# Attention, unit network, attention and quantised MLP in one kernel: the first softmax's shift moved to GpSimd, its row sums to VectorE

**Trace summary.** How to read it: one execution, slowest core, us unless ns; L and a number is a source line. 1 busy time by engine, 2 the same in 40 slices (tenths; PEclk the granted TensorE clock), 3 DMA queues, 4 the chain that set the end, 5 groups by cost and what they waited for, 6 DMA issues and landing times.

```text
span 179.1 us, 4360 instructions
## 1 busy us (share of the span) xinstructions
PE 167.0 (93%) x1339; PEld 126.9 (71%) x1339; DVE 150.5 (84%) x621; ACT 141.1 (79%) x342; POOL 101.0 (56%) x136
## 2 busy tenths in 40 slices
PE   6979998998999999999899997997899999999992
PEld 5749887785689686869558665396348787767792
DVE  1689999997798998998888987869899997948784
ACT  0647661679897999998999999999989987966700
POOL 2224261573055482987335457484585898798492
PEclk9999999999999999999999999999999999999999
DMA  4995000242005013031081160070013214531113
GB/s 148 303 388 180 0 0 0 58 114 70 4 0 117 0 34 91 2 89 32 0 149 32 32 144 2 7 173 2 4 33 98 45 57 90 94 62 59 59 62 120
DMA packets 16839, 13.21 MB, mean 74 GB/s; under 512 B 9520, under 2 KB 13744, under 8 KB 16816
## 3 DMA queue, kind: packets, MB, share of 16 engines
q1 hardware_dynamic: 16672, 12.92, 28.0%
q10 hardware_dynamic: 144, 0.02, 0.1%
HBM read 4.54 MB, written 2.10 MB: 37 GB/s over the span
## 4 chain that ended last, share of the span: by engine, by line
PE 42%; ACT 22%; DVE 12%; issue 10%; DMA 5%; SPq 4%; POOL 3%; DVEq 0%; ACTq 0%; POOLq 0%
ACT u L584 12%; PE ps L1681 12%; DMA spread<-sB 5%; PE ps L1448 4%; SPq L278 4%; PE ps L1633 3%; PE ps L1634 3%; PE ps L1530 2%; PE ps L1600 2%; PE ps L1537 2%; ACT pC L559 2%; PE ps L1510 2%; PE ps L1511 2%; ACT pA L549 1%; POOL rsE L386 1%
## 5 line engine op out<-in xcount | busy, mean ns | idle before, releaser
L584 ACT ACTIVATE u<-spread,b_s,cols 128x512 f32<-128x512 f32 x64 | 48.7, 808 | 1.7 <-DMA spread<-sB 1.7
L1681 PEld LDWEIGHTS ps<-wc,gel 128*128 128x128 f32 x256 | 30.5, 191 | 1.6 <-issue 0.6
L1681 PE MATMUL ps<-wc,gel 128*128 128x129 f32 x256 | 31.5, 275 | 0.0
L596 ACT ACTIVATE gel<-ps 128x512 f32<-128x512 f32 x32 | 18.3, 595 | 2.9 <-PE ps L1634 1.5
L1530 PE MATMUL ps<-u,pack 128*32 128x512 f32 x128 | 16.4, 602 | 1.1 <-ACT u L584 0.9
L364 POOL TENSOR_TENSOR aA<-pA,rsA 128x256 f32<-128x256 f32 x8 | 5.0, 624 | 21.2 <-DVE rsA L885 21.2
L601 ACT ACTIVATE sq<-gel 128x512 f32<-128x512 f32 x24 | 14.3, 629 | 1.7 <-PE ps L1642 1.6
L386 POOL TENSOR_TENSOR rsE<-vc,neg_half 128x4 f32<-128x4 f32 x8 | 9.9, 1236 | 6.2 <-DVE vc L1074 6.1
L549 ACT ACTIVATE pA<-simA,mxA 128x64 f32<-128x64 f32 x32 | 10.7, 343 | 3.1 <-DVE mxA L869 3.1
L1510 PE MATMUL ps<-w,xTA 128*128 128x128 f32 x64 | 12.8, 282 | 0.0
L1633 PE MATMUL ps<-turned,wfc_q 128*128 128x512 f16 x32 | 12.2, 382 | 0.6 <-DVE X L1082 0.5
(11 more groups left out here) (168 smaller groups left out, 466.6 us busy)
## 6 DMA issues: line engine op xcount, KB each, us to landing
spread<-sB SPq DMA_DIRECT2D x32, 128.0 KB, 2.4
X<-in_x SPq DMA_DIRECT2D x8, 256.0 KB, 6.6
out<-X SPq DMA_DIRECT2D x7, 256.0 KB, 2.2
cT<-in_ctxT SPq DMA_DIRECT2D x2, 256.0 KB, 4.6
CTX<-in_ctx SPq DMA_DIRECT2D x2, 256.0 KB, 6.0
pack<-in_pack SPq DMA_DIRECT2D x1, 384.0 KB, 6.3
wqv<-in_wqv SPq DMA_DIRECT2D x1, 256.0 KB, 5.3
wfc<-in_wfc SPq DMA_DIRECT2D x1, 256.0 KB, 6.1
```

The costliest lines, as they stand in the source:

```text
L584: act.activation(u[:, c, :], spread[g % 2][:, be, :], ACT.Relu, bias=b1_s[:, c:c + 1], scale=col(C_U1 + c)).then_inc(B["u"], 1)
L596: act.activation(gel[g % 2][:, c, :], bank((KP, KQ)[c % 2]), ACT.Gelu).then_inc(Dd["gel"], 1)
L1681: last = pe.matmul(o_pair[pair_of(g)][:, k // 2, k % 2, :], gel[g % 2][:, c, k * P:(k + 1) * P], wc[:, c, :], start=c == 0, stop=c == HC - ...
```

**Starting point.**

| what | value |
|---|---|
| time, median of 3 (lowest to highest) | 180.07 us (179.15 to 180.41) |
| profiled execution: its own time, and its span | 180.85 us, 179.1 us |
| TensorE matmul busy | 167.0 us (93%) |
| TensorE weight loads busy | 126.9 us (71%) |
| VectorE busy | 150.5 us (84%) |
| ScalarE busy | 141.1 us (79%) |
| GpSimd busy | 101.0 us (56%) |
| chain that ended last, by engine | PE 42%, ACT 22%, DVE 12%, issue 10%, DMA 5%, SPq 4%, POOL 3% |

**Computes.**

```python
def _layernorm(x, axis):                      # (x - mean) / sqrt(var + 1e-5)
...
    def _L0_xattn_ref(encoder_hc, decoder_hq, w_sim, b_sim, W_qv, b_qv):
        Sim = (encoder_hc @ w1)[:, :, None] + (decoder_hq @ w2)[:, None, :] + jnp.einsum('bid,bjd->bij', encoder_hc * w3, decoder_hq) + b_sim[0]
        A = jax.nn.softmax(Sim, axis=2)
        hq_hat = jnp.einsum('bij,bjd->bid', A, decoder_hq)
        Batt = jax.nn.softmax(jnp.max(Sim, axis=2), axis=1)
        hc_bar = jnp.einsum('bi,bid->bd', Batt, encoder_hc)[:, None, :]
        hc_hat = jnp.broadcast_to(hc_bar, encoder_hc.shape)
        feats = jnp.concatenate([encoder_hc, hq_hat, encoder_hc * hq_hat, encoder_hc * hc_hat], axis=-1)
        return feats @ W_qv + b_qv
...
    x = x + _L0_xattn_ref(_layernorm(x, axis=-1), ctx_1024, ...)                # A
    x = x + _L0_ffn_ref(_layernorm(x, axis=-1), ...)      # B: s = x@Win+bin; h = relu(s*W1+b1); g = sum(h*W2)+b2; g@Wout+bout
    x = x + _L1_xattn_ref(_layernorm(x, axis=-1), ctx_1024, ctx_1024, ...)      # C: softmax(qk/sqrt(H)) v
    x = x + _L1_ffn_ref(_layernorm(x, axis=-1), ...)      # D, E: gelu(x@Wq_fc), layernorm, @Wq_proj, ternary weights
    return x
```

**Patch.** In stage A, GpSimd adds the negated row maximum to the scores in place (one operation over 128x256 a group). ScalarE then takes all exponentials of a group in one activation without bias or sum. VectorE sums the rows of the result before it takes the reciprocals. The loads of the keys and of the second group of x come earlier against wqv and pack1, some stores and transposing transfers change places, and the order of calls on GpSimd, ScalarE, VectorE and TensorE is new throughout. Apart from the functions shown, no operation differs. The diff, cut:

```diff
@@ -192,7 +192,7 @@
             return {n: sem(f"{chain}_{n}") for n in names.split()}
 
         A = stage_sems("A", "bn mv ve rstd xn xT_mm xT s_mm sim mx mxT_mm m4 m4d gm_mm gmax msh eb hc_mm esum erec hc w14 "
-                            "p rs a aT_mm aT hq_mm prod out_mm x")
+                            "p shifted sums rs a aT_mm aT hq_mm prod out_mm x")
         B = stage_sems("B", "bn mv ve rstd xn xT_mm xT s_mm s u sum acc xb out_mm x")
         C = stage_sems("C", "bn mv ve rstd xT_mm xT s_mm mx sh p rs a aT_mm aT out_mm x")
         Dd = stage_sems("D", "bn mv ve rstd xn hi lo fc_mm gel sqV sqA q01 q23 q012 q gs01 gs012 gs ss_mm ss ssT_mm sst")
@@ -294,11 +294,11 @@
 
             load_x(0)
             load_keys_transposed(0)
+            load_x(1)
             sp.dma_start(wqv[:, :, :], wqv_in.rearrange("p (k n) -> p k n", k=4)).then_inc(ld["wqv"], 16)
-            load_x(1)
+            load_keys_transposed(1)
             sp.dma_start(pack1[:, :], pack1_in).then_inc(ld["pack1"], 16)
             load_keys(0)
-            load_keys_transposed(1)
             sp.dma_start(pack2[:, :], pack2_in).then_inc(ld["pack2"], 16)
             load_x(2)
             load_x(3)
@@ -316,18 +316,18 @@
             spread_units(4)
             spread_units(5)
             turn_halves(0)
+            spread_units(6)
             turn_halves(1)
-            spread_units(6)
             spread_units(7)
             turn_halves(2)
+            store(0)
             turn_halves(3)
-            store(0)
             turn_halves(4)
+            turn_halves(5)
             store(1)
-            turn_halves(5)
             turn_halves(6)
+            turn_halves(7)
             store(2)
-            turn_halves(7)
             store(3)
             store(4)
             store(5)
@@ -365,6 +365,12 @@
                                    p[g % 2][:, :, :].rearrange("p t (b j) -> p (t b) j", b=2),
                                    rs[:, g, :].unsqueeze(2).to_broadcast([P, 4, SK]), ALU.mult).then_inc(ch["a"], 1)
 
+
+            def shift_scores(g):
+                pool.wait_ge(A["mx"], g + 1)
+                s = simA[g % 2][:, :, :].rearrange("p t (b j) -> p (t b) j", b=2)
+                pool.tensor_tensor(s, s, mxA[:, g, :].unsqueeze(2).to_broadcast([P, 4, SK]), ALU.add).then_inc(A["shifted"], 1)
+
             def add_bout(g):
                 if g == 0:
                     pool.wait_ge(S0["bo2"], 1)
@@ -409,86 +415,94 @@
             constants()
             rstd(A, nA, 0)
             rstd(A, nA, 1)
+            shift_scores(0)
             normalise(A, pA, rsA, aA, 0)
             rstd(A, nA, 2)
+            shift_scores(1)
             normalise(A, pA, rsA, aA, 1)
+            shift_scores(2)
             rstd(A, nA, 3)
+            rstd(B, nB, 0)
             rstd(A, nA, 4)
-            rstd(B, nB, 0)
             normalise(A, pA, rsA, aA, 2)
+            shift_scores(3)
+            rstd(A, nA, 5)
             rstd(B, nB, 1)
+            normalise(A, pA, rsA, aA, 3)
             add_bout(0)
-            rstd(A, nA, 5)
-            normalise(A, pA, rsA, aA, 3)
+            add_bout(1)
+            shift_scores(4)
             rstd(A, nA, 6)
-            add_bout(1)
+            normalise(A, pA, rsA, aA, 4)
             rstd(B, nB, 2)
-            normalise(A, pA, rsA, aA, 4)
-            rstd(A, nA, 7)
+            shift_scores(5)
+            rstd(B, nB, 3)
             rstd(C, nC, 0)
-            rstd(B, nB, 3)
-            normalise(C, pC, rsC, aC, 0)
             normalise(A, pA, rsA, aA, 5)
             add_bout(2)
+            normalise(C, pC, rsC, aC, 0)
             rstd(B, nB, 4)
...
@@ -542,13 +556,9 @@
                 act.activation(dst[g % 2][:, :], src, ACT.Copy).then_inc(ch["xT"], 1)
 
             def exps_A(g):
-                act.wait_ge(A["mx"], g + 1)
+                act.wait_ge(A["shifted"], g + 1)
                 need(act, A["a"], g - 1)
-                for q in range(4):
-                    t, b = q // 2, q % 2
-                    last = act.activation(pA[g % 2][:, t, b * SK:(b + 1) * SK], simA[g % 2][:, t, b * SK:(b + 1) * SK], ACT.Exp,
-                                          bias=mxA[:, g, q:q + 1], accum_out=smA[:, g, q:q + 1])
-                last.then_inc(A["p"], 1)
+                act.activation(pA[g % 2][:, :, :], simA[g % 2][:, :, :], ACT.Exp).then_inc(A["p"], 1)
 
             def exps_C(g):
                 act.wait_ge(C["sh"], g + 1)
@@ -610,145 +620,145 @@
 
             load_columns()
             similarity_keys(0)
+            similarity_keys(1)
+            evac_xT(A, xTA_ps(0), xTA, 0)
             keys_by_w2(0)
-            evac_xT(A, xTA_ps(0), xTA, 0)
+            evac_xT(A, xTA_ps(1), xTA, 1)
             exps_A(0)
-            evac_xT(A, xTA_ps(1), xTA, 1)
+            batch_exps(0)
             keys_by_w2(1)
-            batch_exps(0)
             evac_aT(A, aTA_ps(0), aTA, 0)
             projected_keys(0)
+            weight_sums()
             exps_A(1)
-            weight_sums()
+            projected_keys(1)
+            evac_xT(A, xTA_ps(2), xTA, 2)
             batch_exps(1)
-            similarity_keys(1)
-            evac_xT(A, xTA_ps(2), xTA, 2)
             evac_aT(A, aTA_ps(1), aTA, 1)
-            projected_keys(1)
             exps_A(2)
+            batch_exps(2)
+            evac_xT(A, xTA_ps(3), xTA, 3)
+            evac_xT(B, xTB_ps, xTB, 0)
             key_values(0)
-            batch_exps(2)
-            evac_xT(B, xTB_ps, xTB, 0)
-            evac_xT(A, xTA_ps(3), xTA, 3)
             unit_inputs(0)
             evac_aT(A, aTA_ps(2), aTA, 2)
-            key_values(1)
-            evac_xT(B, xTB_ps, xTB, 1)
+            batch_exps(3)
             exps_A(3)
-            batch_exps(3)
-            unit_inputs(1)
             units(0, 0)
             units(0, 1)
+            evac_xT(A, xTA_ps(4), xTA, 4)
             units(0, 2)
             units(0, 3)
+            evac_xT(B, xTB_ps, xTB, 1)
             units(0, 4)
-            evac_xT(A, xTA_ps(4), xTA, 4)
             units(0, 5)
             evac_aT(A, aTA_ps(3), aTA, 3)
+            exps_A(4)
+            unit_inputs(1)
+            batch_exps(4)
+            key_values(1)
             units(0, 6)
             units(0, 7)
+            evac_xT(A, xTA_ps(5), xTA, 5)
             units(1, 0)
             unit_sums(0)
-            exps_A(4)
             units(1, 1)
+            evac_xT(B, xTB_ps, xTB, 2)
+            evac_aT(A, aTA_ps(4), aTA, 4)
             units(1, 2)
-            batch_exps(4)
             units(1, 3)
-            evac_xT(B, xTB_ps, xTB, 2)
+            unit_inputs(2)
             evac_xT(C, xTC_ps, xTC, 0)
+            exps_A(5)
             units(1, 4)
+            batch_exps(5)
             units(1, 5)
...
@@ -880,8 +890,12 @@
                 dve.tensor_tensor(shC[:, g, :].rearrange("p (t b) -> p t b", b=2), mxC.rearrange("p (t b) -> p t b", b=2),
                                   nC["rstd"][:, g, :].rearrange("p (b t) -> p t b", b=2), ALU.mult).then_inc(C["sh"], 1)
 
+            def row_sums_A(g):
+                dve.wait_ge(A["p"], g + 1)
+                dve.tensor_reduce(smA[:, g, :], pA[g % 2][:, :, :].rearrange("p t (b j) -> p (t b) j", b=2), AX_X, ALU.add).then_inc(A["sums"], 1)
+
             def row_scale(ch, sm, rs, g):
-                dve.wait_ge(ch["p"], g + 1)
+                dve.wait_ge(A["sums"] if ch is A else C["p"], g + 1)
                 dve.reciprocal(rs[:, g, :], sm[:, g, :]).then_inc(ch["rs"], 1)
 
             def tile_max(g):
@@ -1083,319 +1097,327 @@
                                              ALU.mult, ALU.add).then_inc(E["x"], 1)
 
             stats(A, nA, 0)
+            unit_biases()
             aggregate(A, nA, 0)
+            stats(A, nA, 1)
             norm(A, nA, xnA, 0)
-            stats(A, nA, 1)
+            aggregate(A, nA, 1)
             key_outputs(0)
-            aggregate(A, nA, 1)
-            unit_biases()
             centre_query_weights()
+            norm(A, nA, xnA, 1)
             key_term(0)
             row_max_A(0)
-            norm(A, nA, xnA, 1)
+            stats(A, nA, 2)
             tile_max(0)
-            stats(A, nA, 2)
+            tile_max_diagonal(0)
+            aggregate(A, nA, 2)
+            row_sums_A(0)
+            batch_max(0)
             row_scale(A, smA, rsA, 0)
-            tile_max_diagonal(0)
+            batch_shift(0)
             stats(A, nA, 3)
-            batch_max(0)
-            batch_shift(0)
-            aggregate(A, nA, 2)
+            stats(A, nA, 4)
             key_term(1)
+            batch_sum(0)
+            norm(A, nA, xnA, 2)
+            batch_scale(0)
             row_max_A(1)
+            batch_mean(0)
+            product(0)
+            fold_mean(0)
+            tile_max(1)
+            row_sums_A(1)
+            tile_max_diagonal(1)
+            row_scale(A, smA, rsA, 1)
+            stats(A, nA, 5)
             key_outputs(1)
-            batch_sum(0)
```

(320 more changed lines are left out.)

350 lines of the change are left out of this document (155 added, 195 removed).

**After the run.** New time over old: 1.0317, so slower.

The changed kernel takes 185.68 us (median; 184.7 to 186.13) beside 179.93 us for the kernel before: 1.0317 times the time, 95% interval 1.0256 to 1.0377. I had forecast 178.0 us.

The account below looks back on a forecast made before the run. ScalarE, full from 40 to 140 us, was taken to carry most of the chain there, with VectorE nearly full before 40 us. 3.8 us saved, 1.7 us given back: 180.07 - 2.1 = 178.0 us, range 175.2 to 181.8.

Parts of the forecast that it names:

- 3.8 us saved: ScalarE, stage A exponentials: about 0.95 us a group goes, counted for the four groups behind 40 us; up to 3.8 us.
- 1.7 us given back: VectorE before 40 us, nearly full: four of the new row sums, about 0.42 us each, add 1.7 us.
- The orders: I count nothing: New orders may fill some early ScalarE idle time; wqv's load moves one load back, others come forward; nothing counted.
- The opposite outcome that I named: TensorE absorbs ScalarE's saving, all eight sums (3.4 us) lie on VectorE's chain: 183.5 us; slower by over 1% 0.24.

**Why the prediction was wrong.**

The prediction was 178.0 us, from 3.8 us saved on ScalarE and 1.7 us given back on VectorE, with nothing counted for the new orders. The kernel took 185.68 us.

- **The main cause.** TensorE's granted clock, 1.00 throughout before, fell to 0.50 from 17.8 to 21.2 us and from 28.0 to 34.8 us, 0.9 and 1.2 us behind two short waits of TensorE (0.57 and 0.62 us). With the same kernel and six idle products that filled these two waits the clock stayed at 1.00 in the profiled execution (0.991 or more in all ten runs) and the time was 180.95 us, 1.0038 times the kernel before (0.9998 to 1.0079). The fills left the two pairs of calls as far apart as they were (1.02 us for 0.98, 0.89 for 0.90), so what they gave back is not the waits' own length but the clock: 4.7 of the 5.75 us lost. The half clock cost so much because it lay in the stretch ahead of the units: ScalarE's first unit came at 43.5 us for 38.7 before, and at 38.6 with the waits filled.
- **The price of half a clock.** The mean clock of 10 to 40 us is short by 0.11, 0.16 and 0.24, over three times 10 us: 5.1 us. With the clock held the first unit came 4.9 us earlier. By the Trainium skill, "TensorE: Matmul & The Clock Gate", section "Terms", a block of the chip watches how busy TensorE is, and what is lost is the throttled time times the share of the clock withheld. By that rule 10.2 us at half clock are an estimated loss of 5.1 us, and the trace agrees with its 4.9 us.
- **"The orders: I count nothing" was the step that failed.** I read ScalarE's list for what comes earlier, and not TensorE's for what stands behind what. Two places were in the diff: the first group's attended product right behind its transposes, with ScalarE's copy (0.38 us) in between, and the third group's maxima spread right behind being turned, with VectorE's reduction and diagonal in between. With the new orders and the old arithmetic the same two waits measured 0.56 and 0.62 us, so TensorE's list makes them. The load order, which I had looked at, shows no stall of its own: with the waits filled, the first unit comes 0.1 us earlier than before.
- **"3.8 us saved" failed as well.** I took ScalarE, the fullest engine from 40 to 140 us, to set the time there, so that 0.95 us a group would arrive in full for the four groups in that stretch. Its size on ScalarE was right: a group's exponentials took 0.42 us where I had estimated 0.45, and ScalarE's busy time fell by 7.2 us. But that time did not bound the kernel. In the kernel before with nothing but the shorter exponentials (the shift and the sums left out), 7.0 us of ScalarE's time were gone and the kernel took 180.07 us, 0.9967 of the kernel before (0.9931 to 1.0003), so not more than 1.3 us for the 3.8. TensorE, 18.4 to 20.0 us busy in each 20 us from 40 to 140 us, took over: its share of the chain rose from 42% to 48%. ScalarE at 96% of that stretch was read as its bound where TensorE had 95%. The chain was misread too: I had it run mostly through ScalarE there, but in the kernel before its pieces from 40 to 140 us add up to 36.8 us on ScalarE (20.9 of them units) and 36.0 us on TensorE.
- **"1.7 us given back".** This was the price of four new row sums on a nearly full VectorE before 40 us. The sums took 0.40 us each for 0.42 forecast, and the shifts 0.61 us as forecast. In the old orders the new arithmetic did put the first unit 2.2 us back (40.9 us, at full clock); in the new orders with the clock held the first unit came 0.1 us earlier than before, so there nothing was given back by then. For the whole kernel the parts were not separated. With the clock held, everything added and everything saved leave +0.4% of the time. The new arithmetic in the old orders took 192.54 us, with ScalarE waiting 4.8 us for a badly placed shift and the clock at half behind it.
- **The opposite outcome that I named was the wrong one.** I had all eight sums on the path, 183.5 us. Taking shift and sums out again, with the new orders kept, made the kernel slower, 192.79 us, not faster.

Three things stay open. What exactly lets the clock fall is not shown. Waits like these are not enough: planted in the kernel before, 0.57 and 1.10 us, they left it at 0.997 or more in nine of ten runs, and cost about 1.3 us as plain waits. Nor does one have to stand right ahead of a fall: with the new orders and the old arithmetic the clock fell at 16.1 us behind a wait of 0.27 us, and with two calls exchanged it fell at 24.7 us, 5.2 us behind the last wait. The idle products took away the waits and added work in one, so the two are not told apart either. It was not tried which of the two places is behind which fall. And a better order by hand was not found: with the two calls exchanged on TensorE the waits moved on (0.67 us at 18.9 us, 0.88 us at 27.1 us), and the time was 182.7 to 186.3 us, in step with mean clocks of 0.991 to 0.972.

**What to carry to other kernels.**

When a diff reorders the list of an engine that is busy nearly all the time, look in its list for a call that now stands right behind the one that feeds it by way of another engine; each is a wait of that engine's operation plus the handoffs, here 0.6 us. A wait on TensorE must be priced with the clock too: here 1.2 us of waits came with 5 us of lost clock, and six products that nobody reads were enough to hold it at 0.998 or more in seven of ten runs. Read the clock of each stretch, and the mean clock of each run, before explaining a time by the arithmetic. A saving has to be checked against the next engine's row, and against the chain of that stretch, before it enters the sum: here ScalarE was at 96% and TensorE at 95%, the chain lay on each for about the same time, and 7.0 us less on ScalarE gained at most 1.3 us.

**What the runs showed of the hardware.**

- The granted clock can fall behind a wait of TensorE of no more than 0.57 us, in a stretch that the 10 us rows give as 94% busy, and in the kernel with the new orders and the old arithmetic behind one of 0.27 us. It can stay at half for 6.8 us while TensorE works without a visible pause.
- The fall is not a fixed answer to a wait. The kernel before had a wait of 0.78 us at 9.3 us with the clock at 1.00 throughout. The kernel with the planted waits (0.57 and 1.10 us) ran nine times near 1.00 and once at 0.981, and the one with the filled waits ran seven times near 1.00 and three times at 0.991.
- The time follows the mean clock from run to run of one kernel (the changed one with two calls exchanged): 182.7 us at 0.991, 185.08 at 0.981 and 186.2 to 186.3 at 0.972.
